# Two-layer graph kernel: the stages between the layers made one, 17 blocks of the first sort scattered, one wait of GpSimd moved

## What was changed

Three things:

- 17 instead of 18 blocks of the first sort are scattered: 66 instead of 72 columns at the end of the sort, 128 instead of 138 in the attention. One block more is moved by matmul.
- Gates, weighted sum, layer norm and node product become one stage over five groups of tiles (6, 6, 6, 5, 2). ScalarE multiplies the experts' rows by the gates for the groups after the first, and normalises; VectorE adds and takes the statistics of the next group meanwhile. The loads stand at the start of the stage. GpSimd's scatters of the logits move from the edge stage into this one, so the edge stage gathers its first two blocks at once, and its logits are read back at its start.
- In the edge stage GpSimd's wait for the mixer's attention (o_ready) stands at the fifth column of a block in place of the ninth, where it now waits for the second hidden part (acted).

```diff
-            placing.send(pool, 138)
+            placing.send(pool, 128)
...
-    BLOCKS, TOGETHER = 18, 3
+    BLOCKS, TOGETHER = 17, 3
...
-                placing.send(pool, 72)
+                placing.send(pool, 66)
...
+class NodesBetween:
+    GROUPS = ((0, 6), (6, 12), (12, 18), (18, 23), (23, 25))
+    FIRST = 1
...
+    def gpsimd(self, pool):
+        H = self.H
+        self.gates.gpsimd(pool)
+        pool.wait_ge(self.dst_ready, 1)
+        pool.wait_ge(self.cleared.sem, 16)
+        for lo, hi in self.GROUPS:
+            for t in range(lo, hi):
+                pool.wait_ge(self.kept, t + 7)
+                pool.indirect_dma_start(out=self.m.hs_placed,
+                                        out_offset=bass.IndirectOffsetOnAxis(ap=self.dst_i[:, t:t + 1], axis=0),
+                                        in_=self.rows[:, t, D + H:], in_offset=None,
+                                        bounds_check=128 * self.ed.cols - 1, oob_is_err=False).then_inc(self.placed, 16)
+        pool.wait_ge(self.placed, 16 * NT)
...
+    def vector(self, dve):
...
+        def combine(g):
+            lo, hi = self.GROUPS[g]
+            if g >= self.FIRST:
+                x = self.group(m.X, g)
+                for i, e in enumerate((1, 2, 3, 0)):
+                    dve.wait_ge(self.gated, 4 * (g - self.FIRST) + i + 1)
+                    dve.tensor_tensor(x, x, self.group(self.ex.place[e], g), ALU.add)
+                    dve.drain()
+                return
+            for e in (1, 2, 3, 0):
+                for t in range(lo, hi):
+                    dve.scalar_tensor_tensor(self.x(t), self.y(e, t), gates.gate[:, t, e:e + 1], self.x(t), ALU.mult, ALU.add)
+                dve.drain()
...
+        gates.vector(dve)
+        dve.sem_inc(self.kept, 6)
+        dve.wait_ge(self.ex.back, 32 * self.ex.E)
+        last = len(self.GROUPS) - 1
+        for g in range(last + 1):
+            combine(g)
+            if g:
+                norm(g - 1)
+            variance(g)
+            if g == 0:
+                self.prepare(dve)
+                self.places(dve)
+            if g >= 2:
+                add_rows(g - 2)
+        norm(last)
+        add_rows(last - 1)
+        add_rows(last)
+
+    def scalar(self, act):
...
+        for g, (lo, hi) in enumerate(self.GROUPS):
+            act.wait_ge(self.var_ready, g + 1)
+            act.sqrt(self.var[:, lo:hi], self.var[:, lo:hi]).then_inc(self.std_ready, 1)
+            if self.FIRST < g + 2 < len(self.GROUPS):
+                gate(g + 2)
+            act.wait_ge(self.norm_ready, g + 1)
+            for t in range(lo, hi):
+                act.activation(m.XN[:, t * D:(t + 1) * D], self.x(t), ACT.Identity, bias=self.less[:, t:t + 1],
+                               scale=self.rstd[:, t:t + 1]).then_inc(self.normed, 1)
+            for t in range(lo, hi):
+                act.wait_ge(self.turned, t + 1)
+                act.copy(xt[:, :, t * P:(t + 1) * P], self.turned_bank(t).rearrange("p (k n) -> p k n", k=K2)
+                         ).then_inc(self.moved, 1)
...
                     elif not half and column == 4:
-                        pool.wait_ge(S["z_ready"], c + 2)
+                        pool.wait_ge(S["o_ready"], c + 2)
                     elif not half and column == 8:
-                        pool.wait_ge(S["o_ready"], c + 2)
+                        pool.wait_ge(S["acted"], c * FC + 2)
...
-                edges.clear(pool)
                 x.mask(pool)
                 gather(0)
-                edges.gpsimd(pool)
-                for t in range(1, nb):
+                gather(1)
+                edges.first_own(pool)
+                for t in range(2, nb):
                     gather(t)
...
                 x.load_keys(sp)
                 edges.bounds(sp)
+                edges.reload(sp)
                 x.load(sp)
-                edges.sync(sp)
...
-                gates0(m)
-                combine0(m, ex)
+                between_layers(m, ex, ed1)
         if stop >= 4:
-            with Stage(m):
-                m.s_logits = m.sb("s_logits", [P, NT, 2])
-                with Stage(m):
-                    layer_norm(m, "ln2", Gnn1Nodes(m, m.s_logits, ed1.start))
-                gnn1_edges_mix1(m, ed1)
+            gnn1_edges_mix1(m, ed1)
```

More of the change, by code:

```diff
@@ L1494, in bounds, with reload @@
             self.loads(sp, self.hi_i[:, :], nodes_of(self.ed.start, 1))
+    def reload(self, sp):
+        self.back(sp, self.raw, self.placed.rearrange("(p t) h -> p t h", p=128))
     def sync(self, sp):
@@ L1503, in clear, with first_own @@
         pool.memset(self.raw, 0.0).then_inc(self.zeroed, 1)
-    def gpsimd(self, pool):
+    def first_own(self, pool):
         pool.wait_ge(self.idx_ready, 1)
@@ L1509, in gpsimd @@
                                 ).then_inc(self.own_sem, 16)
+    def gpsimd(self, pool):
+        self.first_own(pool)
         pool.wait_ge(self.cleared, 16)
@@ L2068, in top_two @@
         done.then_inc(ready, 1)
-def gates0(m):
-    nc, io = m.nc, m.io
+class Gates0:
     H, E, C = 4, 4, 16
-    m.gate0 = m.sb("gate0", [P, NT, E])
-    with Stage(m):
[L2077 to L2141, removed]
@@ new lines, in __init__ @@
+    def __init__(self, m):
+        self.m, E, C = m, self.E, self.C
+        self.st = m.sb("gt_st", [P, NT, 6])
+        self.mean, self.var, self.tmp = (m.sb("gt_" + x, [P, NT]) for x in ("mean", "var", "tmp"))
+        self.s, self.sel, self.gate = (m.sb("gt_" + x, [P, NT, E]) for x in ("s", "sel", "gate"))
+        self.gt, self.eq = (m.sb("gt_" + x, [P, NT, E, E]) for x in ("gt", "eq"))
+        self.low = m.sb("gt_low", [P, E, E])
+        self.low_ready, self.var_ready, self.std_ready, self.s_ready, self.s_exp, self.ready = (
+            m.sem("gt_" + x) for x in ("low_ready", "var_ready", "std_ready", "s_ready", "s_exp", "ready"))
@@ new lines, in gpsimd @@
+    def gpsimd(self, pool):
+        E, low = self.E, self.low
+        pool.memset(low[:, :, :], 1.0)
+        pool.drain()
+        pool.affine_select(out=low[:, :, :], in_=low[:, :, :], compare_op=ALU.is_gt, fill=0.0,
+                           base=0, pattern=[[1, E], [-1, E]], channel_multiplier=0)
+        pool.drain().then_inc(self.low_ready, 1)
+    def vector(self, dve):
+        m, H, E, C = self.m, self.H, self.E, self.C
+        par, st, mean, var, tmp, s, gt, eq, low, sel = (
+            m.gate_par, self.st, self.mean, self.var, self.tmp, self.s, self.gt, self.eq, self.low, self.sel)
+        a = m.agg0
+        all_nodes = lambda x: x.unsqueeze(1).broadcast_to((P, NT, C))
+        by_node = lambda x: x.unsqueeze(2).broadcast_to((P, NT, C))
+        dve.tensor_tensor(a[:, :, :], a[:, :, :], all_nodes(par[:, 0, :]), ALU.add)
+        dve.drain()
+        for t in range(NT):
+            dve.bn_stats(st[:, t, :], a[:, t, :])
+        dve.drain()
+        moments(dve, st, mean[:, :], var[:, :], tmp[:, :], C).then_inc(self.var_ready, 1)
+        dve.wait_ge(self.std_ready, 1)
+        dve.reciprocal(tmp[:, :], var[:, :])
+        dve.tensor_tensor(a[:, :, :], a[:, :, :], by_node(mean[:, :]), ALU.subtract)
+        dve.drain()
+        dve.tensor_tensor(a[:, :, :], a[:, :, :], by_node(tmp[:, :]), ALU.mult)
+        dve.drain()
+        dve.tensor_tensor(a[:, :, :], a[:, :, :], all_nodes(par[:, 1, :]), ALU.mult)
+        dve.drain()
+        dve.tensor_tensor(a[:, :, :], a[:, :, :], all_nodes(par[:, 2, :]), ALU.add)
+        dve.drain()
+        dve.tensor_reduce(s[:, :, :], a[:, :, :].rearrange("p t (h e) -> p t e h", h=H), AX.X, ALU.add)
+        dve.drain()
+        dve.tensor_scalar(s[:, :, :], s[:, :, :], 1.0 / H, None, ALU.mult)
+        dve.drain()
+        dve.wait_ge(self.low_ready, 1)
+        top_two(dve, s, E, gt[:, :, :, :], eq[:, :, :, :], low[:, :, :], sel[:, :, :])
+        dve.tensor_reduce(tmp[:, :], s[:, :, :], AX.X, ALU.max)
+        dve.drain()
+        wide = tmp[:, :].unsqueeze(2).broadcast_to((P, NT, E))
+        dve.tensor_tensor(s[:, :, :], s[:, :, :], wide, ALU.subtract).then_inc(self.s_ready, 1)
+        dve.wait_ge(self.s_exp, 1)
+        dve.tensor_tensor(s[:, :, :], s[:, :, :], sel[:, :, :], ALU.mult)
+        dve.drain()
+        dve.tensor_reduce(tmp[:, :], s[:, :, :], AX.X, ALU.add)
+        dve.drain()
+        dve.reciprocal(tmp[:, :], tmp[:, :])
+        dve.drain()
+        dve.tensor_tensor(self.gate[:, :, :], s[:, :, :], wide, ALU.mult)
+        dve.drain().then_inc(self.ready, 1)
@@ L2144 @@
+    def scalar(self, act):
+        act.wait_ge(self.var_ready, 1)
+        act.sqrt(self.var[:, :], self.var[:, :]).then_inc(self.std_ready, 1)
+        act.wait_ge(self.s_ready, 1)
+        act.activation(self.s[:, :, :], self.s[:, :, :], ACT.Exp).then_inc(self.s_exp, 1)
 class ExpertWeights:
@@ L2177, in __init__ @@
         self.place = [near[:P, 0:NT * D], arena.all[:P, 0:NT * D], arena.all[:P, NT * D:2 * NT * D], m.XN]
+        self.spare = near[:, NT * D:]
+        self.rows = arena.all[:P, 0:NT * (D + 4)]
```

(183 more changed lines are left out.)

23 lines of the change are left out of this document (3 added, 20 removed).

## The program it belongs to

```
# layer 0, end: gate per node and expert, top two of four
g  = layernorm(gat(x)).mean over heads           # [N, 4]
g  = softmax(g masked to its two largest)
x += sum over e of g[:, e] * expert_e(h)         # four experts, D wide
# layer 1, start
h  = layernorm(x)
Wh = h @ W + b                                   # [N, 256]
s  = (Wh * a_own).sum(heads), (Wh * a_near).sum(heads)   # two logits each
# then, for each edge: softmax of leaky_relu(s_own + s_near), weighted sum of Wh
```

## Where the time went without the edit

| | |
|---|---|
| time, median of 3 | 3163.95 us (3156.15 to 3167.01) |
| the profiled execution's own time / its span | 3156.8 / 3155.1 us |
| busy PE / DVE / ACT / POOL | 69% / 55% / 41% / 54% |
| scatters of the first sort (line 982) | 288, 317.8 us busy, 257.6 us idle before them |
| gathers of the second layer (line 3110) | 400, 389.9 us busy, 122.4 us idle before them |
| gates on DVE | 1668.31 to 1682.32 us |
| weighted sum of the experts on DVE (line 2278) | 100 instructions, 1683.06 to 1723.22 us |
| layer norm and node product on DVE | 1724.40 to 1803.99 us |
| last transfer of that stage issued (line 102, the own logits) | 1804.34 us |
| scatters of logits in the edge stage (line 1512) | 25, 1852.91 to 1890.36 us on POOL |

### Profiler output for the unedited kernel

The page is one execution under the profiler, slowest core; times in us unless marked ns, Lnnn a source line. Parts: engine busy times, 40 slices in busy tenths (PEclk is TensorE's granted clock), DMA queues, the critical chain, the costliest instruction groups (busy, mean ns, idle before and its releaser), DMA issues. The chain is left out here.

```text
span 3155.1 us, 46159 instructions
## 1 busy us (share of the span) xinstructions
PE 2164.5 (69%) x14786; PEld 1672.9 (53%) x14786; DVE 1724.4 (55%) x3920; ACT 1299.5 (41%) x3055; POOL 1691.7 (54%) x1619
## 2 busy tenths in 40 slices
PE   4587292553499997486420485787876389999998
PEld 4462152442466664363220364666665266999997
DVE  7889445996211223889768655666666750111113
ACT  3359135673121221268600116676774022344442
POOL 0256564665277777877730167777772327344441
PEclk9999696777599998599855687788888579999999
DMA  3130035000313123144212235666662204346335
GB/s 89 67 114 1 22 68 108 10 1 1 64 26 87 42 42 88 30 139 89 48 54 48 45 81 180 203 204 211 213 213 110 65 24 136 122 170 241 121 120 128
DMA packets 183823, 301.49 MB, mean 96 GB/s; under 512 B 91318, under 2 KB 142633, under 8 KB 173204
## 3 DMA queue, kind: packets, MB, share of 16 engines
q1 hardware_dynamic: 104008, 168.04, 17.7%
q0 software_dynamic: 79680, 131.91, 15.1%
HBM read 266.22 MB, written 105.73 MB: 118 GB/s over the span
## 5 line engine op out<-in xcount | busy, mean ns | idle before, releaser
L1893 POOL DMA_INDIRECT ge_near<-gat_src,s_other x512 | 529.9, 1035 | 162.2 <-issue 154.6
L982 POOL DMA_INDIRECT pl_table<-s_key,s_other x288 | 317.8, 1103 | 257.6 <-DMA pl_table<-s_key,s_other 176.9
L3110 POOL DMA_INDIRECT he_buf<-wh_dram,s_other x400 | 389.9, 975 | 122.4 <-issue 121.5
L2771 ACT ACTIVATE x_hT<-bank,x_w 128x128 f32<-128x128 f32 x448 | 164.4, 367 | 262.6 <-PE bank L2714 231.4
L3230 ACT ACTIVATE he_buf<-he_buf,he_e 128x128 f32<-128x128 f32 x800 | 236.3, 386 | 2.8 <-issue 0.4
L2258 DVE TENSOR_TENSOR XN<-bank,arena 125x256 f32<-125x256 f32 (+1 forms) x100 | 42.4, 424 | 308.6 <-PE bank L2226 308.6
L2714 PEld LDWEIGHTS bank<-x_xT,x_w 128*128 128x128 f32 x1792 | 208.7, 192 | 2.8
L2714 PE MATMUL bank<-x_xT,x_w 128*128 128x128 f32 x1792 | 209.0, 275 | 0.0
L2724 PE MATMUL bank<-x_w,x_hT 128*128 128x256 f32 x896 | 202.5, 379 | 0.0
L3342 DVE SCALAR_TENSOR_TENSOR he_buf<-he_buf,he_cont 128x256 f32<-128x256 f32 x375 | 183.0, 488 | 29.1 <-issue 0.9
L2226 PE MATMUL bank<-arena 128*125 128x256 f32 x800 | 181.7, 385 | 23.2 <-ACT arena L2239 23.2
(11 more groups left out here) (726 smaller groups left out, 5723.1 us busy)
## 6 DMA issues: line engine op xcount, KB each, us to landing
he_result<-he_buf SPq DMA_DIRECT2D x25, 2080.0 KB, 7.9
XN<-s_a_dram SPq DMA_DIRECT2D x57, 512.0 KB
x_y<-XN SPq DMA_DIRECT2D x24, 448.0 KB
ge_near<-gat_src,s_other POOLq DMA_INDIRECT x512
x_x<-zero SPq DMA_DIRECT2D x1, 7196.0 KB, 40.8
x_xs<-x_x SPq DMA_DIRECT2D x56, 128.5 KB, 2.1
he_buf<-wh_dram,s_other POOLq DMA_INDIRECT x400
arena<-x_y SPq DMA_DIRECT2D x2, 2800.0 KB
```

Of the source, the lines that this page charges most:

```text
L982: pool.indirect_dma_start(out=self.table, out_offset=bass.IndirectOffsetOnAxis(ap=self.goal[:, c:c + 1], axis=0), in_=self.val[:, c:c + 1] ...
L1893: pool.indirect_dma_start(out=G[:, c, 0:HF + H], out_offset=None, in_=m.gat_src, in_offset=bass.IndirectOffsetOnAxis(ap=ed.other[:, c:c + ...
L2771: act.activation(self.hT[u % 2][:, f, :], m.ps[f % 4][:, 0:TS], ACT.Gelu, bias=self.rb1[u % self.B][:, f:f + 1]).then_inc(self.racted, 1)
L3110: pool.indirect_dma_start(out=buf[j][:, c, 0:HF + H], out_offset=None, in_=m.wh_dram, in_offset=bass.IndirectOffsetOnAxis(ap=ed.other[:, t ...
```

## Forecast, written ahead of the run

GpSimd was taken to end sort and attention, VectorE to limit the work between the layers, GpSimd's gathers to bound the edge stage. Savings 26 + 34 + 12 = 72 us gave 3092 us, range 3068 to 3118 us.

## Measured

Change in run time: -2.5%.

| | before | after |
|---|---|---|
| time, median of 8 | 3164.09 us (3155.66 to 3168.99) | 3084.76 us (3078.76 to 3089.82) |
| ratio after / before | | 0.9752, 95% interval 0.9737 to 0.9767 |
| the profiled execution's own time / its span | 3156.8 / 3155.1 us | 3094.39 / 3092.3 us |
| gates begin → edge stage begins | 1668.96 → 1816.62, 147.7 us | 1659.48 → 1769.02, 109.5 us |
| edge stage begins → its last gather | 1816.62 → 2380.78, 564.2 us | 1769.02 → 2320.26, 551.2 us |

The account below looks back on a forecast made before the run.

Parts of the forecast that it names:

- Stages between the layers: Gates to edge stage: VectorE is the limit, 86 us behind the gates; edge stage begins near 1782, about 34 us saved.
- Scatters of sort and attention: GpSimd ends both stages; at 1.64 us a scatter, fewer scatters save 26 us together.
- the slack: In the sort, the block more costs VectorE and TensorE about 5 us, which fits into their 23 us of slack.
- The sort's share: At the end of the sort, six fewer scatters save 9.8 us.
- the price of 1.64 us: GpSimd's cost per scatter, from three scatters that take 4.9 us.
- The attention's share: In the mixer's attention, ten fewer scatters save 16 us and leave GpSimd level with VectorE.
- Edge stage: GpSimd's gathers bound the loop; of 37 us of scatters leaving, about 12 us come back.
- a little more: Edge stage's first iteration: added to the lost 7.75 us wait, making about 12 us.
- The moved wait: Edge stage: costs GpSimd 3 to 4 us in each of a dozen iterations, only in the slower case.
- The slower way: New stage's group waits, the binding moved wait, and scatters not setting stage ends: some 3180 us; chance of slower 0.02.

## Review

### Why the prediction was right

The prediction said 3092 us and 72 us saved; the kernel takes 3084.76 and saves 79.3. Its mechanisms held, and the sum is 7 us short.

**The main cause is that the work between the layers runs in groups of tiles, so that the engines overlap: 38 of the 79 us.** From the gates to the edge stage it took 147.7 us before and 109.5 after. With the merged stage kept, but all tiles in one group, it was 148.5 us again, and the kernel was 40 us slower than the changed one (ratio to before 0.9877 for 0.9752). One merged stage without groups, with the scatters moved into it, therefore gains nothing in that stretch: VectorE waited 12.5 us for ScalarE's normalising and 19.9 us for TensorE's products, and the 25 scatters ran 42 us at its end. Of the 39 us between the two forms 29.7 are VectorE's waits, 4.4 its additional work and 4.9 the end behind it. In five groups ScalarE makes most of the products and the normalising beside VectorE's sums, and GpSimd scatters the first groups' logits meanwhile.

The terms, one by one:

- *Stages between the layers, 34 us said, 38 measured.* The step was to add up what stays on VectorE behind the gates, 86 us, and to take the end of the stage as before, 12 us behind it. VectorE took 82.0 us (1673.07 to 1755.07), with no wait on ScalarE. Of the parts, the sums were too small (34.1 us for 31), and statistics (14.6 for 17), preparation and scales (7.0 for 10) and rows (26.3 for 28) too large. The end took 14.0 us, as the last scatters of the logits end 8.5 us after VectorE. These errors partly cancel. The prediction's own numbers also add up to 36.6 us and not 34: gates from 1668 us on, 14 us for them and 86 behind them end at 1768 us, which it took as 1770.
- *Scatters of sort and attention, 26 us said, 26 measured.* With the 17 blocks alone the kernel's ratio to before was 0.9917 (0.9891 to 0.9942), 26 us, with 18 to 34 as the interval; the traces of kernels with 18 and 17 blocks on one chip show 21 to 24. So the agreement to the microsecond is in part luck. VectorE's block more cost 4.6 us at the sort's end and lay in the slack, as said. Two details were off. The sort's share is 5 to 7 us and not 9.8: its last scatters did take 10 us less (123.6 us for 133.6), so the price of 1.64 us each served, but they began 5 us later, which the prediction did not have and no run explains. The attention's share is 16 to 18 us, for 16 said. And GpSimd was left level with VectorE only in the runs of one chip (0.9 us behind it and 1.9 ahead); in the profile of the changed kernel it ended 3.0 us behind, on another chip up to 6.0.
- *Edge stage, 12 us said, 13 measured.* The forecast was that GpSimd's gathers bound the stage, that 37 us less of scatters would mostly turn into waiting for the mixer, and that the second block's wait of 7.75 us for its gathers and a little more would come back. GpSimd came free 50 us earlier, counting the 12.4 us wait for indices that was hidden as well, and then waited 38.3 us for the mixer at one place, before its 53rd gather. From there on it ran at 1.28 us a gather to the end, as before from the 17th gather on: 36 gathers fewer behind its last stop (45.6 us) and a start 32.7 us later are the 13 us. The size of 12 us was an estimate from one wait and "a little more"; that it came so close is in part luck too. The second block's logits waited for no gather any more; the start of the stage to its last gather fell from 564.2 to 551.2 us. With 30 indirect loads (37.5 us) put where the scatters had been, it rose again to 562.9 and the wait was 7.35 us.
- *The moved wait, nothing said for the likely case, nothing measured.* With the two waits at their old columns the ratio was 0.9752, the same as with the change, and the trace of the changed kernel shows no waiting for the attention at the fifth column, and 0.3 us in all for the hidden part.
- *The slower way* (VectorE and ScalarE waiting on each other in each group, and the moved wait costing 3 to 4 us an iteration) did not come: VectorE shows no wait on ScalarE behind the gates, and the moved wait none that counts.

The parts add up: 26 us for the scatters alone and 54 us for the rest alone, 80 together, against 79 measured. The term that left the sum short is that of the stages between the layers, 4 us too small, half of it lost in the addition. The other 3 are within the intervals of the runs.

The sum could not be read from the two profiles alone. Their spans differ by 62.8 us, and they show 11.5 us less at the end of the attention where kernels on one chip show 21 to 24. The profiled execution of the changed kernel took 3094.39 us, above all of its timed ones (3078.76 to 3089.82).

### What to carry to other kernels

Joining stages paid here because the joined work was cut into groups, so that another engine takes its part while the first goes on; joined without groups the stretch was as long as before (148.5 us for 147.7), with the waits inside it. When an engine that is bound to another's pace is freed of work, look for the next wait that holds it: here 38 of 50 us freed became a wait. Where an engine runs at a fixed pace to a stage's end, count from its last stop. And before a stretch is read from two single profiles, see that it repeats in other runs of the same code.

### What the hardware showed

An indirect DMA of GpSimd takes longer when it is begun during some of VectorE's instructions, and not in others. The timeline of the changed kernel's sort, and two lines of its attention:

```profile
244.61 1.22 DVE L1256 TENSOR_TENSOR XN<-s_a,row 128x2048 f16<-128x2048 f16 x1
244.69 1.97 POOL L982 DMA_INDIRECT pl_table<-s_key,s_other  x1 [0.30 <-issue]
...
246.96 1.07 POOL L982 DMA_INDIRECT pl_table<-s_key,s_other  x1 [0.30 <-issue]
...
554.02 12.95 DVE L885 RECIPROCAL XT<-XT 125x2048 f32<-125x2048 f32 x1
...
559.24 0.96 POOL L982 DMA_INDIRECT pl_table<-s_key,s_other  x1 [7.56 <-DMA pl_table<-s_key,s_other]
```

Alone one takes 0.96 us. Begun 0.08 us behind the 16-bit instruction with two inputs it takes 1.97, and ends 0.83 us after that instruction's end. Of the scatters of 1.6 us and more, the changed kernel has 14 in the sort, all beside such 16-bit instructions, and 21 in the stages behind it: 16 beside 32-bit instructions with two inputs and 5 beside a TENSOR_SCALAR, which has one. 32 of the 35 end 0.83 us after an end of VectorE's instruction, the other three 1.25 us. The 45 that begin during a RECIPROCAL of 13 us, which has one input, take 0.95 to 0.96 us each. All kernels have such long scatters (before the change 11 and 22), so they are not what the change brought. They are a part of why a scatter of the sort's last part costs 1.80 to 1.92 us and not the 1.64 of its quiet end. That VectorE's instruction is the cause was read from these neighbours and not tried by itself. The Trainium skill, "SBUF — State Buffer", section "SBUF: two separate sides", says that VectorE and GpSimd share a port pair that whichever starts first holds for its whole instruction, and that GpSimd cannot write a DMA's descriptors while VectorE runs an instruction in a two-port mode. For a VectorE instruction with two inputs in SBUF the same section of the Trainium skill has the pair held only against a GpSimd operation that reads SBUF. The rows above agree with a block that ends with VectorE's instruction; which mode the instructions ran in, and whether the scatter counts as such a read, no run here shows.

Indirect loads of 8-byte rows by GpSimd start 1.25 us apart, the scatters of the logits 1.50. So 25 loads put in the scatters' place brought back 5.7 of the 13 us (556.9 us from the edge stage's start to its last gather, from 551.2), 30 loads brought back 11.7.

The gap from VectorE's last instruction in the work between the layers to its first in the edge stage was 14.0 us where scatters ended the stage (14.0 to 14.1 with the same code in the other runs in five groups), and 12.6 us before.
